# A one-core mixer kernel: routing by one-hot slot products and row gathers in place of row scatters, VectorE scalars read from columns, a three-part split in four steps, and redrawn timetables

### What is the reference?

```python
x = L0_attn_x
xn = _layernorm(x, axis=-1)
s = _L0_attn_ref(xn, ...)
g = _silu(_L0_ffn_ref(xn, L0_ffn_W1, L0_ffn_W2, L0_ffn_Wg, L0_ffn_bg))
x = x + s * g
xn = _layernorm(x, axis=-1)
s = _L1_attn_ref(xn, ...)
g = _silu(_L1_ffn_ref(xn, ...))
x = x + s * g
...
# _L0_ffn_ref, the routed mixture
logits = xf @ Wg + bg
one_hot = jax.nn.one_hot(jnp.argmax(logits, axis=-1), e, dtype=x.dtype)
h = jax.nn.gelu(jnp.einsum('td,edh->eth', xf, W1), approximate=True)
y = jnp.einsum('eth,ehd->etd', h, W2)
out = jnp.einsum('etd,te->td', y, one_hot)
```

### Which lines change?

Opening: the normalised tokens are stored in plain order. No scatter is made. Instead, for each chunk of eight tiles of tokens VectorE writes one-hot matrices of a token's place in its column of slots (128 wide) and of the column (78 wide); TensorE multiplies them, once with the tile's number and once with the token's number in its tile as the value, and sums over all tiles, which gives for every slot the row of its token. Each block then gathers its 256 token rows with two indirect DMAs, beside the one for its weights. Logits, choice and ranks go in four parts rather than in one, the ranks over tiles are summed by TensorE rather than in a doubling scan on VectorE, and the normalisation itself moves from VectorE to ScalarE. The zero fill of the slots goes.

Pipeline: the last subtraction of the three-part split writes the bf16 part itself; some scalars of VectorE's instructions are read from a column rather than given in the instruction; factors of 0.5 and 1/8 are folded into weights or into operations that are there anyway, which takes one tensor_scalar out of each row. All timetables and seats are redrawn.

```diff
-STEP = 177.9173333
...
+                   676.72683, 717.28697, 717.28897, 734.50213, 734.50413, 766.89427, 914.10992))}}
+STEP = 180.102
...
+    c["counts"] = np.broadcast_to(np.arange(P, dtype=np.float32), (P, P))
+    c["tile_at"] = np.broadcast_to(P * np.arange(TILES, dtype=np.float32), (P, TILES))
+    c["token_p"] = np.arange(P, dtype=np.float32)[:, None]
+    c["expert_key"] = np.broadcast_to(NX - np.arange(NX, dtype=np.float32), (P, NX))
...
+        one_c, tiny_c = sb("one_c", [P, 1]), sb("tiny_c", [P, 1])
+        blocks_l = sb("blocks_l", [NL, LH])
...
-        xs_d = nc.dram_tensor("xs_d", [SLOTS, E], F32, kind="Internal").ap()
+        xs_d = nc.dram_tensor("xs_d", [B * T, E], F32, kind="Internal").ap()
...
+        COLS = NBLK * ST
+        one_q = turn_f[:].rearrange("p r t -> p (r t)")[:, 0:1024].bitcast(BF16).rearrange("p (b n q) -> p b n q", b=2, q=P)
+        one_col, by_tile, by_p = (rotf[:].rearrange("p l a t d -> p (l a t d)")[:, 624 * i:624 * i + 624].bitcast(BF16)
+                                  .rearrange("p (b n k) -> p b n k", b=2, k=COLS) for i in range(3))
+        slot_q, slot_col = xnT_f[:, 272:336], xnT_f[:, 336:400]
+        slot_col_i = xnT_f[:, 400:464].bitcast(I32)
+        x_f_flat = x_f[:].rearrange("p t e -> p (t e)")
+        m_slots = x_f_flat[:, 64:64 + NBLK * ST].bitcast(I32)
...
-            zeros, rows = turn_f[:].rearrange("p r t -> p (r t)"), xs_d.rearrange("(p r) f -> p (r f)", p=P)
-            fills = range(0, SLOTS * E // P, 4 * T)
-            for at in fills:
-                n = min(4 * T, SLOTS * E // P - at)
-                sp.dma_start(rows[:, at:at + n], zeros[:, 0:n]).then_inc(m_filled, 16)
...
+            for c in range(4):
+                yield 24 + 8 * c
+                sp.wait_ge(m_xn, 4 * c + 4)
+                sp.dma_start(xs_d[2048 * c:2048 * c + 2048, :].rearrange("(n p) f -> p n f", p=P), x_part[c]).then_inc(m_sorted, 16)
...
+            def slots(j):
+                for c in range(ST):
+                    nc.gpsimd.indirect_dma_start(
+                        out=slot_ring[:, j % XS, c], out_offset=None, in_=xs_d,
+                        in_offset=bass.IndirectOffsetOnAxis(ap=m_slots[:, ST * j + c:ST * j + c + 1], axis=0)).then_inc(m_xs[j % XS], 16)
...
+            yield 60
+            pool.wait_ge(m_pos, 5)
             for j in range(WS_EARLY):
                 weights(j)
-            for n in range(TILES):
-                nc.gpsimd.indirect_dma_start(
-                    out=xs_d, out_offset=bass.IndirectOffsetOnAxis(ap=pos[:, n:n + 1], axis=0),
-                    in_=x_tile(n), in_offset=None).then_inc(m_sorted, 16)
-            for j in range(WS_EARLY, NBLK):
-                yield block_slot(j - WS_EARLY) - 3
-                if j == WS_EARLY:
-                    pool.wait_ge(m_sorted, 16 * TILES)
-                if j >= WS:
-                    pool.wait_ge(m_y, j - WS + 1)
-                weights(j)
+            for j in range(NBLK):
+                yield block_slot(j - XS) - 1
+                if j == 0:
+                    pool.wait_ge(m_pos, 6)
+                    pool.wait_ge(m_sorted, 16 * 4)
+                if j >= XS:
+                    pool.wait_ge(m_slotT, j - XS + 1)
+                slots(j)
+                if j >= WS_EARLY:
+                    yield block_slot(j - XS) + 1
+                    if j >= WS:
+                        pool.wait_ge(m_y, j - WS + 1)
+                    weights(j)
...
+            def ranks(c):
+
+                pe.wait_ge(m_hot, c + 1)
+                ps, first = rank_bank(c), 16 * c
+                nc.tensor.matmul(ps, tri[:], hot_bf[:, first:first + 16, :], start=True, stop=False, skip_group_check=True)
+                for m in range(15):
+                    last = nc.tensor.matmul(ps[:, NX * (m + 1):].rearrange("p (n e) -> p n e", e=NX), ones_sq[:],
+                                            hot_bf[:, first + m:first + m + 1, :].to_broadcast([P, 15 - m, NX]),
+                                            start=False, stop=(m == 14), skip_group_check=True)
+                last.then_inc(m_ranks, 1)
...
+            for c in range(8):
+                yield 58 + 2.5 * c
+                pe.wait_ge(m_onehot, c + 1)
+                pe.wait_ge(m_valued, c + 1)
+                for n in range(8):
+                    for v, part in enumerate((by_tile, by_p)):
+                        last = nc.tensor.matmul(banks[4][:, 0:COLS], one_q[:, c % 2, n], part[:, c % 2, n],
+                                                start=(c + n + v == 0), stop=(c + n + v == 7 + 7 + 1))
+                last.then_inc(m_placed, 1)
...
+            def normalise(r):
+                if r % 2 == 0:
+                    act.wait_ge(m_shifted, r // 2 + 1)
+                g = r // 2
+                for i in range(NT * (r % 2), NT * (r % 2) + NT):
+                    x = x_tile(8 * g + i)
+                    last = nc.scalar.activation(x, x, ACT.Identity, scale=m_rs[:, g % 4, 1, i:i + 1], bias=m_shift[:, g % 4, i:i + 1])
+                last.then_inc(m_xn, 1)
...
+                nc.scalar.activation(by_p[:, c % 2], one_col[:, c % 2], ACT.Copy, scale=token_p).then_inc(m_valued, 1)
...
-            nc.vector.memset(turn_f[:], 0.0)
...
+            def choose(c):
+
+                dve.wait_ge(m_logits, 4 * c + 4)
+                n = slice(16 * c, 16 * c + 16)
+                bias, key = (row.unsqueeze(1).to_broadcast(tiles_e) for row in (bg_s[:], expert_key))
+                top = m_max[:, n].unsqueeze(2).to_broadcast(tiles_e)
+                link(nc.vector.tensor_tensor(logit[:, n], by_expert(logit_bank(c)), bias, ALU.add))
+                link(nc.vector.tensor_reduce(out=m_max[:, n], in_=logit[:, n], op=ALU.max, axis=AX.X))
+                link(nc.vector.tensor_tensor(first_e[:, n], logit[:, n], top, ALU.is_equal))
+                link(nc.vector.tensor_tensor(first_e[:, n], first_e[:, n], key, ALU.mult))
+                link(nc.vector.tensor_reduce(out=m_max[:, n], in_=first_e[:, n], op=ALU.max, axis=AX.X))
+                link(nc.vector.tensor_tensor(hot_bf[:, n], first_e[:, n], top, ALU.is_equal))
+                link(nc.vector.tensor_reduce(out=m_sum[:, c, :], in_=hot_bf[:, n].rearrange("p n e -> p e n"), op=ALU.add, axis=AX.X))
+                nc.vector.tensor_copy(m_held[:, c, :], m_sum[:, c, :]).then_inc(m_hot, 1)
...
-            yield 61
-            dve.wait_ge(m_early, 16 * 7)
-            dve.wait_ge(m_logits, B)
-            link(nc.vector.tensor_tensor(logit, by_expert(banks[6][:]), bg_s[:].unsqueeze(1).to_broadcast([P, TILES, NX]), ALU.add))
-            link(nc.vector.tensor_reduce(out=m_max, in_=logit, op=ALU.max, axis=AX.X))
-            link(nc.vector.tensor_tensor(first_e, logit, m_max.unsqueeze(2).to_broadcast([P, TILES, NX]), ALU.is_equal))
-            link(nc.vector.memset(before_e[:, :, 0:1], 0.0))
-            for e in range(1, NX):
-                link(nc.vector.tensor_tensor(before_e[:, :, e:e + 1], before_e[:, :, e - 1:e], first_e[:, :, e - 1:e], ALU.max))
-            link(nc.vector.tensor_scalar(before_e, before_e, -1.0, 1.0, ALU.mult, ALU.add))
-            link(nc.vector.tensor_tensor(hot, before_e, first_e, ALU.mult))
-            nc.vector.tensor_copy(hot_bf, hot).then_inc(m_hot, 1)
...
-            while step < TILES:
-                nc.vector.tensor_copy(scan[1 - now][:, 0:step], scan[now][:, 0:step])
-                link(nc.vector.tensor_tensor(scan[1 - now][:, step:], scan[now][:, step:], scan[now][:, 0:TILES - step], ALU.add))
-                step, now = 2 * step, 1 - now
...
+            for c in range(8):
+                yield 56 + 2.5 * c
+                n = slice(8 * c, 8 * c + 8)
+                if c >= 2:
+                    dve.wait_ge(m_valued, c - 1)
+                    dve.wait_ge(m_placed, c - 1)
+                nc.vector.tensor_tensor(one_col[:, c % 2], counts[:, 0:COLS].unsqueeze(1).to_broadcast([P, 8, COLS]),
+                                        slot_col[:, n].unsqueeze(2).to_broadcast([P, 8, COLS]), ALU.is_equal).then_inc(m_eq, 1)
+                nc.vector.tensor_tensor(one_q[:, c % 2], counts.unsqueeze(1).to_broadcast([P, 8, P]),
+                                        slot_q[:, n].unsqueeze(2).to_broadcast([P, 8, P]), ALU.is_equal)
+                dve.wait_ge(m_eq, c + 1)
+                nc.vector.tensor_tensor(by_tile[:, c % 2], one_col[:, c % 2],
+                                        tile_at[:, n].unsqueeze(2).to_broadcast([P, 8, COLS]), ALU.mult).then_inc(m_onehot, 1)
...
+            yield 78
+            dve.wait_ge(m_placed, 8)
+            nc.vector.tensor_scalar(m_slots, banks[4][:, 0:COLS], 0.0, None, ALU.max).then_inc(m_pos, 1)
...
-            link(nc.vector.tensor_tensor(res, res, parts[1], ALU.subtract))
-            yield at + 0.4
-            nc.vector.tensor_copy(parts[2], res).then_inc(inc, 1)
+            nc.vector.tensor_tensor(parts[2], res, parts[1], ALU.subtract).then_inc(inc, 1)
...
```

(186 more changed lines are left out.)

139 lines of the change are left out of this document (63 added, 76 removed), and 462 rows, old and new, of tables (OPEN, TIMES).

### What does the profiler show before the change?

One profiled execution on the slowest core, in us unless ns is written; L12 is line 12 of the kernel. 1 busy time (PEld: TensorE's weight loads), 2 busy tenths in 40 slices (PEclk: granted clock), 3 DMA queues, 4 the chain that ended last, 5 costly groups with the idle time before them and its releaser, 6 DMA issues.

```text
span 3439.0 us, 83502 instructions
## 1 busy us (share of the span) xinstructions
PE 3112.3 (90%) x34007; PEld 1889.5 (55%) x34008; DVE 2466.9 (72%) x5000; ACT 2338.7 (68%) x4758; POOL 1261.4 (37%) x799
## 2 busy tenths in 40 slices
PE   5589799999999999999999999999999999999976
PEld 5168445556564646555565656565555656464644
DVE  6432487868687877878676868778786868687643
ACT  1265467777777786777767776867777777778744
POOL 1622034333333443444333333444443333344343
PEclk9889899999999999999999999999999999999987
DMA  6256110101011111101011111111010101111000
GB/s 190 69 160 187 48 28 14 32 27 38 27 28 31 34 31 34 31 16 33 23 36 29 28 31 34 31 34 31 15 35 22 38 27 28 34 31 31 5 13 4
DMA packets 130458, 138.95 MB, mean 40 GB/s; under 512 B 17972, under 2 KB 112542, under 8 KB 129566
## 3 DMA queue, kind: packets, MB, share of 16 engines
q1 hardware_dynamic: 120368, 104.77, 11.2%
q0 software_dynamic: 9712, 28.85, 2.9%
HBM read 80.87 MB, written 35.39 MB: 34 GB/s over the span
## 4 chain that ended last, share of the span: by engine, by line
PE 46%; DVE 21%; ACT 9%; POOL 6%; issue 4%; DMA 2%; SPq 2%; POOLq 0%; ACTq 0%; DVEq 0%
PE bank L1882 5%; PE bank L1319 4%; DVE turn_f L2056 4%; PE bank L698 4%; PE bank L1926 3%; ACT prob_a L1388 3%; PE bank L1303 3%; PE bank L1332 3%; DVE nmax_a L1443 3%; PE bank L1868 3%; PE bank L1858 2%; PE bank L1849 2%; DVE ss L2049 2%; DVE nmax_f L2063 2%; POOL turn_f L1797 2%
## 5 line engine op out<-in xcount | busy, mean ns | idle before, releaser
L1388 ACT ACTIVATE prob_a<-bank 128x512 f32<-128x512 f32 x1024 | 564.4, 607 | 190.0 <-PE bank L1332 185.2
L1443 DVE TENSOR_REDUCE nmax_a<-bank 128x1 f32<-128x512 f32 x768 | 502.5, 684 | 161.6 <-PE bank L1303 160.5
L1791 POOL TENSOR_TENSOR rn<-ss,minus_half 128x16 f32<-128x16 f32 x128 | 377.8, 2952 | 270.6 <-DVE ss L2051 268.6
L1814 POOL TENSOR_TENSOR rs_f<-rs_f,minus_half 128x4 f32<-128x4 f32 x32 | 32.6, 1018 | 1108.2 <-DVE rs_f L1181 1108.2
L1797 POOL TENSOR_TENSOR turn_f<-turn_f 128x512 f32<-128x512 f32 x256 | 324.3, 1287 | 207.7 <-DVE turn_f L2056 207.7
L1332 PE MATMUL bank<-Qst_a,Kst_a 74*128 74x512 bf16 x1024 | 378.9, 389 | 18.9 <-ACT prob_a L1388 9.5
L1944 ACT ACTIVATE area<-bank 128x512 f32<-128x512 f32 x640 | 349.9, 603 | 63.2 <-PE bank L1882 55.2
L2056 DVE TENSOR_TENSOR turn_f<-area,rotf 128x1024 f32<-128x1024 f32 x256 | 307.6, 1219 | 8.7 <-POOL area L1801 6.2
L1303 PE MATMUL bank<-Kst_a,Qst_a 72*128 72x512 bf16 x768 | 302.2, 394 | 5.4 <-DMA Kst_a<-dk_a 1.2
L1319 PE MATMUL bank<-prob_a,V_a 128*9 128x512 f32 x2048 | 274.5, 609 | 13.2 <-ACT prob_a L1388 11.8
L1801 POOL TENSOR_TENSOR area<-turn_f,rn 128x1024 f32<-128x1024 f32 x128 | 267.5, 2090 | 19.0 <-POOL turn_f L1797 0.9
(11 more groups left out here) (288 smaller groups left out, 7007.4 us busy)
## 6 DMA issues: line engine op xcount, KB each, us to landing
Qst_a<-dq_a SPq DMA_DIRECT2D x192, 96.0 KB
Kst_a<-dk_a SPq DMA_DIRECT2D x192, 96.0 KB
dq_a<-prob_a SPq DMA_DIRECT2D x80, 128.0 KB
dk_a<-prob_a SPq DMA_DIRECT2D x48, 128.0 KB
area<-xs_d SPq DMA_DIRECT2D x39, 128.0 KB, 4.3
ys_d<-otok_f SPq DMA_DIRECT2D x39, 128.0 KB, 1.9
x_a<-in_x_in SPq DMA_DIRECT2D x16, 256.0 KB, 2.8
xs_d<-turn_f SPq DMA_DIRECT2D x4, 1024.0 KB, 9.9
```

The lines of the kernel that those rows point to most:

```text
L1388: nc.scalar.activation(dst, bk.full(act, product)[0:rows, :], func, **kw).then_inc(a_emptied["act"], 1)
L1443: nc.vector.tensor_reduce(out=nmax_a[:, g, t, j:j + 1], in_=bk.full(dve, f)[:], op=ALU.max, axis=AX.X, negate=True).then_inc(emptied, 1)
L1791: nc.gpsimd.tensor_tensor(rn[:, t % 2], ss[:, t % 2], minus_half[:], ALU.pow).then_inc(f_root, 1)
```

### What were the times without the change?

| | before |
|---|---|
| time, median of 3 | 3463.22 us (3461.16 to 3474.72) |
| the profiled execution: its own time, span | 3440.83 us, 3439.0 us |
| granted TensorE clock, mean | 0.974 |
| PE busy | 3112.3 us (90%) |
| DVE busy | 2466.9 us (72%) |
| ACT busy | 2338.7 us (68%) |
| POOL busy | 1261.4 us (37%) |

### What was expected?

Scatters that hold back the blocks were taken to bound the opening, and TensorE, busy 1895 of 2000 us, the pipeline. 3463 - 50 (opening) - 28 (pipeline) = 3385 us, range 3330 to 3430.

### What happened to the run time?

Change in run time: -1.6%.

The changed kernel took 3414.79 us (median of 4 runs, 3412.04 to 3426.32) against 3468.6 us of before in the same comparison: ratio 0.9842, 95% interval 0.9812 to 0.9872, or 54 us less. The profiled execution of after took 3426.3 us, its longest; that of before took 3440.8 us, shorter than every timed one of the same kernel, here and in the later comparisons (3450.8 to 3489.4). The two traces therefore differ by only 14.5 us in span, and further traces were needed to see where 54 us come from.

The account below looks back on a forecast made before the run.

Parts of the forecast that it names:

- The scatters, 81 us, leave the path; 50 us of it count.: Opening: without the scatters blocks start some 60 to 70 us earlier, but only TensorE's idle time, 50 us, can be won.
- its three parts, 7.5, 36 and 8: Opening: TensorE idle time to win, 7.5 us from 100 to 150, 36 from 150 to 200, perhaps 8 from 350 to 400.
- three indirect DMAs a block, 149 us for 39 blocks: Opening, GpSimd: at 1.27 us each the indirect DMAs take 149 us for 39 blocks, which stays below TensorE's work.
- The table of slots: Opening: the slots should be known near 115 us, and blocks start some 60 to 70 us earlier.
- The eight chunks of one-hot matrices: Opening, VectorE: eight chunks replace the scatters, about 2.7 us each, 22 us in all.
- the hole that the prediction counted: Opening: TensorE nearly idle behind the scatters, 14.0 us busy of the 50 from 150 to 200; 36 us to win.
- Small instructions are freed, and the redrawn order gives back a fifth of the idle time, 25 to 30 us.: Pipeline: a held-up 1080 ns tensor_scalar a row goes, shortening chains; the redrawn order wins a fifth of about 148 us idle.
- The rival, an order that costs TensorE 4 us a row, to 3473 us.: Pipeline: the redrawn order costs 60 us over 15 full rows, eating the opening's gain, to 3473 us; slower given 0.05.

### Why was the prediction right, and where it was wrong?

The prediction was 3385 us in a range of 3330 to 3430, faster, from 50 us in the opening and 28 in the pipeline. The kernel took 3414.8, 54 us less than before. The direction and the range held; one of the two terms was mis-sized, and the reason given for the other was only half right.

**Main cause of the outcome.** The kernel gains in two places. With the new opening put on the old pipeline of rows it took 3440.1 us against 3468.2, 31 us less (ratio 0.9911, interval 0.9877 to 0.9945). The other part is the split in four steps and the folded factors: with these added, and nothing else, it took 3411.4, another 29 us. The scalars read from columns and the redrawn timetables on top of that gain nothing together: 3414.8.

**"The scatters, 81 us, leave the path; 50 us of it count."** The scatters did leave, but the term measured 31 us where 50 were forecast (its three parts, 7.5, 36 and 8, add up to 51.5). Three things can stand behind the 19 us that are missing, of which one is priced by a run.

- The prediction said that three indirect DMAs a block, 149 us for 39 blocks, stay below TensorE's work. This step failed. They leave no room: at 1.25 us each they are 3.75 us a block, and TensorE, when nothing holds it, does a block in 3.74. And a wait comes on top that the sum did not have: every second block GpSimd stops for 1.8 us, because TensorE's signal that a transposition is done reaches it and VectorE 2.5 us late (the transposition ends at 286.64 us, and VectorE's copy of it starts at 289.13). So the blocks go at 4.48 us. In a kernel that loads rows in plain order instead of gathering them, and so leaves out sending the rows to their experts' blocks, that signal came in 0.04 us, the blocks went at 3.74 us, row 0's first gather of expert outputs came at 344.9 us instead of 365.4, and the kernel took 3398.4 us. So the gathers cost 16 to 20 us, some 4 of them before the first block, whose transposition starts at 149.3 us without them and at 153.1 with them. Why they hold the signals up stays open.
- The table of slots was forecast near 115 us, and the first row gather, which needs it, was issued at 138.2. The eight chunks of one-hot matrices would take 21 us, as forecast (22). But each engine works in one fixed order, and it puts row 0's attention between the chunks: the first two start 17.3 us apart instead of 2.6. No run was made with the chunks together, so what this costs is not known; TensorE has other work then.
- TensorE runs that work at a granted clock of 0.67 to 0.73 from 50 to 200 us. In the trace that the sum was read from it had 1.00 from 50 to 150 and 0.56 from 150 to 200, where it stood nearly idle; yet from 50 to 100 us it was about as busy (29.0 us after, 30.9 before). Whether the change has lowered the clock is not shown: the old opening with the new pipeline had 0.65, 0.53 and 0.50 in these three stretches. This too was not priced by a run.

**The baseline of the opening was one trace.** In the trace that the sum was read from, which took 3440.8 us where every timed execution took 3450.8 to 3489.4, the opening ended at 372.0 us, and after the change at 365.4, a gain of 6.6 and not 50. A second trace of the kernel before, of 3466.0 us, ended it at 400.1, and the old opening with the new pipeline at 394.2. In these two, while GpSimd issued scatters, signals between the other engines came up to 23 us late: a matmul ends at 138.7 and the reduction that waits for it starts at 161.9. TensorE then did 19.8 us of work between 100 and 150 us instead of 42.5. The traces say, then, that most of the opening's 31 us is that this no longer happens, and not the hole that the prediction counted; that its term came as near as it did is partly luck. That the scatters cause it is suggested, no more: two of three traces with scatters show waits of this length, and none of six without. The 2.5 us behind the gathers look like the same thing on a smaller scale. For the scatters it was not isolated, and what holds the signals up stays open.

**"Small instructions are freed, and the redrawn order gives back a fifth of the idle time, 25 to 30 us."** The size was right: 25 us between the old and the new pipeline behind the new opening (3440.1 to 3414.8). The reason was half right, and that the size came out is partly luck. Taking instructions out works: 29 us with the order of before, for one copy and one tensor_scalar less a row and two additions with a factor, one behind each gate, that became plain additions. Which of these it is was not separated. Reading a scalar of VectorE's instructions from a column frees nothing. With nothing beside it the instruction takes 233 ns where the form with the number in it takes 174, and it is held up while GpSimd works just the same, 343 to 458 ns in the mean against 293 to 427. With the order of before, columns cost 46 us (3411.4 to 3457.7); with the new order they cost 7, within the error. The new order gave 43 us where the columns were, and 3 where they were not: it was no gain of its own, as the prediction had it, but mends what the columns break.

The traces show how VectorE waits. A gate product (mix_f, two inputs in SBUF) that takes 0.74 us when free took 3.26 us, until 0.55 us after two instructions of GpSimd had ended. And with the order of before, changing only the form of some instructions, by 58 ns each, moved the waits to others that had not changed: a small subtraction (on mparts_a) went from 168 to 596 ns in the mean. The Trainium skill, in "SBUF — State Buffer", section "Who interferes with whom", says that the two engines share one pair of ports as an exclusive lock, taken by VectorE's copies and tensor_scalars in a two-port mode and by its instructions with two inputs in SBUF against one of GpSimd that reads there, and that "Issue order, not op shape, decides who blocks." By that rule both readings are expected, and the traces agree; only the wait lasted over more than one instruction of GpSimd.

**The rival, an order that costs TensorE 4 us a row, to 3473 us.** It did not come. From row 2 to row 15 a row takes 188.0 us after and 188.7 before. It was the old order that did not go with the new instructions: under the timetables of before a row takes 190.5 us with scalars from columns.

### What carries over to other kernels?

Set a new per-block cost on one engine against the time of one block on the engine that limits, not against the whole stretch: here 3.75 us against 3.74 would have shown that there was no room, even before any late signal. Where VectorE's instructions wait for GpSimd's, remove instructions rather than change their form, and judge a form and an order only together: a form that costs 46 us in one order costs 7 in another. And before a gain is summed from the idle time of one trace, see a second trace of the same kernel: here the stretch in question differed by 28 us between two executions.

### What did the runs show of the hardware?

- With 64 scatters of 128 rows being issued back to back, a hand-over between TensorE and VectorE took up to 23 us in one of two executions of the same kernel, at full clock (1.00) on TensorE; in the other the same work ran at its usual pace.
- Indirect DMAs issued back to back by GpSimd cost 1.25 us each (0.94 and 0.30). In blocks of two gathers and one load of weights a stop of 1.8 us came every sixth, and at the same moment a signal of TensorE reached VectorE 2.5 us late; with only one indirect DMA every 3.74 us the signal took 0.04 us and no stop came.
- A VectorE instruction on 128 x 16 numbers took 58 to 59 ns more with its scalar read from a column than with the number in the instruction or as a copy (233 to 234 ns against 174 to 175).
- The mean granted clock did not tell the time: the kernel before took 3440.8 us at 0.974 and 3466.0 at 0.98, and its timed executions 3450.8 us at 0.964 and 3489.4 at 0.973.
